# Two of 80 gathered chunks loaded row by row from two engines, and the last node tiles of each layer regrouped

## The edit

PERIOD goes from 6 to 5. In each period of 80 chunks SyncE loads one chunk row by row and ScalarE loads another one, 5 iterations later; ScalarE's rows are issued between its steps of a tile. The indices of a tile's share of rows, 25 or 26, are read into registers at once. In layer 1 the last three iterations work off one tile more; in layer 2 tiles 96 and 97 are normalised, turned and stored together. The output batches are 13 of 7 tiles, one of 4 and one of 3 in place of 14 of 7.

```diff
-PERIOD = 6
-BUNCH = 8
+PERIOD = 5
+    PARTS = [(b * FB, FB) for b in range(BATCHES - 1)] + [(TILES - FB, 4), (TILES - 3, 3)]
-        hrow = sb("hrow", [P, 2, W])
+        hrow = sb("hrow", [P, 4, W])
-        PIECES = (ITERS - 2) // PERIOD - 1
+        PIECES = (FULL - PERIOD * CPG) // (PERIOD * CPI) - 1
+        ASTART = PERIOD // 2 + 1
-        def piece(n, j):
+        def piece(n, j, late):
-            k = (n + 1) // (2 * PERIOD) - 1
-            return k if j == CPG - 1 and (n + 1) % (2 * PERIOD) == 0 and 1 <= k <= PIECES else 0
+            k = (n + 1 - late * PERIOD) // (2 * PERIOD) - 1
+            return k if j == CPG - 1 and (n + 1 - late * PERIOD) % (2 * PERIOD) == 0 and 1 <= k <= PIECES else 0
...
             def piece_rows(c, t):
...
-                lo, hi = m * P // PERIOD, (m + 1) * P // PERIOD
-                for e0 in range(lo, hi, BUNCH):
-                    w = min(BUNCH, hi - e0)
-                    _, at = nc.values_load_multi_w_load_instructions(
-                        hidx[0:1, k % 2, e0:e0 + w], engines=[mybir.EngineType.SP], min_val=0, max_val=N - 1,
...
+                lo, hi = share(m)
+                _, at = nc.values_load_multi_w_load_instructions(
+                    hidx[0:1, k % 2, lo:hi], engines=[mybir.EngineType.SP], min_val=0, max_val=N - 1,
...
# ScalarE
+            def late_rows(c, i, at, fifths):
...
+                for e in range(fifths[0] * len(at) // 5, fifths[1] * len(at) // 5):
+                    act.dma_start(hrow[lo + e:lo + e + 1, 2 + k % 2, 0:width(c)],
+                                  (tab2 if c else tab1)[bass.ds(at[e], 1), :]).then_inc(ha_in[c][k % 2], 16)
...
+                for i in range(ITERS):
+                    selT_copy(2 * i, 0)
+                    if due(i - 3):
+                        relu_mixed(i - 3)
+                    selT_copy(2 * i, 1)
+                    if due(i - 3):
+                        table_row(i - 3)
+                    at = late_nodes(0, i)
+                    late_rows(0, i, at, (0, 1))
+                    selT_copy(2 * i + 1, 0)
+                    selT_copy(2 * i + 1, 1)
+                    if due(i - 2):
+                        lift(i - 2)
+                    late_rows(0, i, at, (1, 5))
...
+                for i in range(ITERS - 1):
+                    if due(i - 4):
+                        normed_turned(i - 4)
+                    at = late_nodes(1, i)
+                    late_rows(1, i, at, (0, 2))
+                    if due(i - 3):
+                        normed(i - 3)
+                    if due(i - 4):
+                        values_out(i - 4)
+                    if due(i - 2):
+                        relu_rows(i - 2)
+                    late_rows(1, i, at, (2, 5))
...
# TensorE
+                for i, first, step in ((ITERS - 3, 6, 3), (ITERS - 2, 2, 4), (ITERS - 1, 1, 3)):
+                    for j in range(CPI):
+                        if i == ITERS - 3 and j == 2:
+                            mix(i - 3)
+                        if i == ITERS - 3 and j == 5:
+                            project(0, i - 3)
+                        if j == first:
+                            turn(0, i - 2, i % 2)
+                        if j == first + step:
+                            mix(i - 2)
+                        if j == first + 2 * step + (i == ITERS - 3):
+                            project(0, i - 2)
+                        chunk(0, 2 * i + j // CPH, j % CPH)
+                turn(0, TILES - 2, TILES % 2)
+                turn(0, TILES - 1, 1 - TILES % 2, pT[1])
+                for t in (TILES - 2, TILES - 1):
+                    mix(t)
+                    project(0, t)
...
+                turn(1, TILES - 2, TILES % 2)
+                turn(1, TILES - 1, 1 - TILES % 2, agg[0])
+                turn_normed(TILES - 3)
+                project(1, TILES - 2)
+                project_last()
+                attention_values(TILES - 3)
+                attention_last()
```

More of the change, by code:

```diff
@@ L147, in build_gnn @@
         assert X3 + KT * XW <= 2 * FB * D and XW >= D + HEADS
[L148 to L151, removed]
+        h_last = tmp[:, 0, 0:D]
+        hT_last = tsb[:, :, :].rearrange("p t (k n) -> p t k n", k=KH)
+        stats = sb("stats", [P, 2, 6])
+        mv = sb("mv", [P, 2, 2])
+        rs = sb("rs", [P, 4, 2])
+        nrm = sb("nrm", [P, 2, 2])
         flag_i = sb("flag_i", [1, 1], I32)
@@ L337, in build_gnn @@
         f_idx = [sem("f_idx0"), sem("f_idx1")]
-        f_in = [sem(f"f_in{b}") for b in range(BATCHES)]
+        f_in = [sem(f"f_in{k}") for k in range(len(PARTS))]
         f_sh = sem("f_sh")
@@ L361, in build_gnn, with fed, edges_of, share @@
         whole = FULL // P * P
-        PIECES = (ITERS - 2) // PERIOD - 1
-        assert PERIOD * CPI * (PIECES + 1) <= FULL
-        def piece(n, j):
-            k = (n + 1) // (2 * PERIOD) - 1
-            return k if j == CPG - 1 and (n + 1) % (2 * PERIOD) == 0 and 1 <= k <= PIECES else 0
+        PIECES = (FULL - PERIOD * CPG) // (PERIOD * CPI) - 1
+        ASTART = PERIOD // 2 + 1
+        assert PERIOD % 2 and PIECES * PERIOD + ASTART <= ITERS - 1
+        def piece(n, j, late):
+            k = (n + 1 - late * PERIOD) // (2 * PERIOD) - 1
+            return k if j == CPG - 1 and (n + 1 - late * PERIOD) % (2 * PERIOD) == 0 and 1 <= k <= PIECES else 0
+        def fed(n, j):
+            return piece(n, j, 0) > 0 or piece(n, j, 1) > 0
+        def edges_of(k, late):
+            return (((k + 1) * 2 + late) * PERIOD * CPG - 1) * P
+        def share(m):
+            return m * P // PERIOD, (m + 1) * P // PERIOD
         def landed(H):
-            return 16 * sum(min(CPG, C - n % HALVES * CPG) - (piece(n % HALVES, CPG - 1) > 0)
+            return 16 * sum(min(CPG, C - n % HALVES * CPG) - fed(n % HALVES, CPG - 1)
                             for n in range(H % PORTIONS, H + 1, PORTIONS))
-        def filled(c, k):
-            return c * len(range(2 - k % 2, PIECES + 1, 2)) + (k + 1) // 2
         def cols(t):
@@ L489, in fast_output, with load_part, store_part @@
             def fast_output():
-                sp.wait_ge(g_agg, 2 * HALVES)
[L491 to L501, removed]
+                def load_part(k):
+                    t, n = PARTS[k]
+                    sp.dma_start(obr[:, k % OB, 0:n, :], xres[t * P:(t + n) * P, :].rearrange("(t p) d -> p t d", p=P))\
+                      .then_inc(f_res[k % OB], 16)
+                def store_part(k):
+                    t, n = PARTS[k]
+                    whole = n - (t + n == TILES)
+                    sp.dma_start(out[t * P:(t + whole) * P, :].rearrange("(t p) d -> p t d", p=P),
+                                 obr[:, k % OB, 0:whole, :]).then_inc(f_out[k % OB], 16)
+                    if whole < n:
+                        sp.dma_start(out[(TILES - 1) * P:N, :], obr[0:LAST, k % OB, whole, :]).then_inc(f_out[k % OB], 16)
+                K = len(PARTS)
+                sp.wait_ge(g_agg, 2 * HALVES)
+                for k in range(OB):
+                    load_part(k)
+                for k in range(K):
+                    sp.wait_ge(f_ob, k + 1)
+                    store_part(k)
+                    n = k - 1 + OB
+                    if k >= 1 and n < K:
+                        if sum(PARTS[n]) > TILES - AR:
                             sp.wait_ge(c2_r, 16 * TILES + 16)
                         sp.wait_ge(f_out[n % OB], 16 * (n // OB))
-                        load_res(n, n % OB, obr)
+                        load_part(n)
                 for q in range(OB):
-                    sp.wait_ge(f_out[q], 16 * (len(range(q, BATCHES, OB)) + (q == (BATCHES - 1) % OB)))
+                    sp.wait_ge(f_out[q], 16 * (len(range(q, K, OB)) + (q == (K - 1) % OB)))
             def load_self(c, t):
@@ L524, in piece_rows @@
                 if m == 0:
-                    sp.wait_ge(h_idx[k % 2], 16 * filled(c, k))
+                    sp.wait_ge(hs_idx, 16 * (c * PIECES + k))
                     n = c * HALVES + (k - 1) * 2 * PERIOD
@@ L528, in piece_rows @@
                         sp.wait_ge(g_agg, n)
-                lo, hi = m * P // PERIOD, (m + 1) * P // PERIOD
-                for e0 in range(lo, hi, BUNCH):
-                    w = min(BUNCH, hi - e0)
-                    _, at = nc.values_load_multi_w_load_instructions(
-                        hidx[0:1, k % 2, e0:e0 + w], engines=[mybir.EngineType.SP], min_val=0, max_val=N - 1,
[L534 to L537, removed]
+                lo, hi = share(m)
+                _, at = nc.values_load_multi_w_load_instructions(
+                    hidx[0:1, k % 2, lo:hi], engines=[mybir.EngineType.SP], min_val=0, max_val=N - 1,
+                    skip_runtime_bounds_check_because="indices of edges are node numbers")
+                for e in range(lo, hi):
+                    sp.dma_start(hrow[e:e + 1, k % 2, 0:width(c)],
+                                 (tab2 if c else tab1)[bass.ds(at[e - lo], 1), :]).then_inc(hs_in[c][k % 2], 16)
```

(225 more changed lines are left out.)

68 lines of the change are left out of this document (37 added, 31 removed).

## What the kernel has to compute

```python
h = relu(layernorm(x))                              # [12500, 256]
h = h @ W_pre + b_pre
for W, b in ((W1, b1), (W2, b2)):                   # src, dst: the edges and one loop per node
    h = h @ W
    msgs = h[src] * (dinv[src] * dinv[dst])[:, None]
    h = relu(segment_sum(msgs, dst, n) + b)
x = x + h @ W_post + b_post
xt = relu(layernorm(x)) @ weight                    # 4 heads of 64
alpha = softmax(leaky_relu(al[src] + ar[dst], 0.01), axis=heads)   # al, ar: xt times attn_l, attn_r per head
tmp = einsum('nh,nhd->nd', alpha[:n], xt[dst[:n]])
out = x + tile(tmp, 4)
```

## Baseline

| | |
|---|---|
| median of 3 runs | 4242.09 us (4242.08 to 4245.43) |
| profiled execution, its span | 4242.09 us, 4240.3 us |
| granted TensorE clock, mean | 0.779 |
| busy: PE, DVE, ACT, POOL | 2761.0, 1335.6, 390.9, 3030.8 us |
| POOL idle from layer 1's last gather to layer 2's first | 32.41 us |
| POOL idle from layer 2's last gather to the first of the attention | 30.83 us |

### Its profile

One profiled execution on the slowest core, in us unless ns is written; L12 is line 12 of the kernel. 1 busy time (PEld: TensorE's weight loads), 2 busy tenths in 40 slices (PEclk: granted clock), 3 DMA queues, 4 the chain that ended last, 5 costly groups with the idle time before them and its releaser, 6 DMA issues.

```text
span 4240.3 us, 43228 instructions
## 1 busy us (share of the span) xinstructions
PE 2761.0 (65%) x10350; PEld 2194.3 (52%) x10350; DVE 1335.6 (31%) x3047; ACT 390.9 (9%) x1156; POOL 3030.8 (71%) x3210
## 2 busy tenths in 40 slices
PE   3367777767766767776756677766656666655654
PEld 2355555556555555555544456645444444544443
DVE  8422222222222222222213433333333333333348
ACT  2310000000000000000000000000000000000010
POOL 0377777777777777777667777777777777777756
PEclk8587777777778777778768877788888887778877
DMA  5444444444444444444334444444444444444436
GB/s 183 150 119 121 121 124 121 121 123 121 123 121 120 123 121 121 123 121 121 98 108 125 126 126 128 127 127 126 127 127 126 128 126 125 128 126 125 126 104 198
DMA packets 301045, 535.72 MB, mean 126 GB/s; under 512 B 80166, under 2 KB 201716, under 8 KB 300788
## 3 DMA queue, kind: packets, MB, share of 16 engines
q0 software_dynamic: 151744, 409.37, 36.2%
q1 hardware_dynamic: 149044, 123.55, 10.1%
HBM read 480.92 MB, written 51.74 MB: 126 GB/s over the span
## 4 chain that ended last, share of the span: by engine, by line
PE 62%; issue 19%; DVE 16%; POOL 2%; ACT 0%; DMA 0%; POOLq 0%; DVEq 0%; ACTq 0%
PE ps L1061 46%; DVE sel L1346 8%; DVE acc L1485 5%; PE ps L995 4%; PE ps L903 4%; PE ps L996 3%; POOL lsrc L667 2%; PE ps L897 2%; PE ps L1032 1%; PE ps L1023 1%; DVE sel L1210 1%; DVE xin L1200 1%; PE ps L1043 0%; PE ps L920 0%; PE ps L921 0%
## 5 line engine op out<-in xcount | busy, mean ns | idle before, releaser
L667 POOL DMA_INDIRECT big<-tab,idx x3096 | 2929.7, 946 | 1133.7 <-issue 1130.4
L1061 PE MATMUL ps<-big,sel 128*128 128x257 f32 (+1 forms) x6212 | 2037.0, 479 | 1226.8 <-issue 1085.7
L1061 PEld LDWEIGHTS ps<-big,sel 128*128 128x128 f32 x6212 | 1429.2, 243 | 1588.9 <-issue 1194.8
L1485 DVE SCALAR_TENSOR_TENSOR acc<-ps,here,acc 128x257 f32<-128x257 f32 (+1 forms) x392 | 190.1, 485 | 2756.4 <-PE ps L1061 2756.2
L1346 DVE TENSOR_TENSOR sel<-rel,ps 128x1024 f32<-128x1024 f32 x392 | 474.4, 1211 | 0.0
L995 PE MATMUL ps<-xin,Wc 128*128 128x128 f32 x784 | 205.9, 412 | 1.3 <-ACT xin L759 1.3
L995 PEld LDWEIGHTS ps<-xin,Wc 128*128 128x128 f32 x784 | 182.3, 303 | 37.6 <-issue 16.7
L1485 DVE SCALAR_TENSOR_TENSOR acc<-ps,beyond,acc 128x257 f32<-128x257 f32 (+1 forms) x392 | 186.6, 476 | 0.0
L766 ACT ACTIVATE xin<-ps,b_c 128x128 f32<-128x128 f32 x196 | 61.2, 363 | 1060.3 <-PE ps L996 1060.3
L996 PE MATMUL ps<-xin,bc_row 1*128 1x128 f32 x392 | 140.6, 455 | 0.0
L667 POOL DMA_INDIRECT lsrc<-ltab,idx x98 | 93.1, 950 | 60.4 <-DMA ltab<-lcol 30.8
(11 more groups left out here) (165 smaller groups left out, 1458.7 us busy)
## 6 DMA issues: line engine op xcount, KB each, us to landing
big<-tab,idx POOLq DMA_INDIRECT x3096, 2.8
hrow<-tab SPq DMA_DIRECT2D x1920, 1.0 KB
hrow<-tab SPq DMA_DIRECT2D x1920, 1.0 KB
tab<-big SPq DMA_DIRECT2D x14, 910.0 KB, 5.2
acc<-tab SPq DMA_DIRECT2D x98, 130.0 KB, 2.4
tab<-tsb SPq DMA_DIRECT2D x98, 128.0 KB, 2.6
acc<-tab SPq DMA_DIRECT2D x98, 128.0 KB, 4.0
xres<-acc SPq DMA_DIRECT2D x98, 128.0 KB
```

What stands on the lines that cost most here:

```text
L667: return pool.indirect_dma_start(out=to, out_offset=None, in_=table, in_offset=bass.IndirectOffsetOnAxis(ap=index, axis=0))
L1061: ins = pe.matmul(sums[H % SUMS][:, 0:n_c], sel[:, H % RING * CPH + j, :], x_j, start=(j == 0), stop=(j == CPH - 1))
L1485: dve.scalar_tensor_tensor(out=row(T, wide), in0=sums[H % SUMS][:, 0:wide], scalar=mask[:, n:n + 1], in1=row(T, wide), op0=ALU.mult, op1=A ...
```

## Timing with the edit

Change in run time: -1.5%.

The change made the kernel faster: 4181.02 us (median of 6 runs, 4176.96 to 4185.03) against 4242.12 us before, a ratio of 0.9853 with a 95% interval of 0.9841 to 0.9866. The median fell by 61.1 us.

A forecast was written before the change was run, and what follows sets the result against it. The prediction took GpSimd's issuing of gathers, 1.25 us each, to bound the kernel, with the two turnovers also on the path. Gains of 52 + 8 + 9 + 2 = 71 us gave 4172 us, between 4154 and 4196 us.

The forecast's parts named there:

- The gathers: GpSimd in both layers: 42 of 3096 gathers fewer at 1.25 us each, 52 us gained.
- The turnover between the layers: GpSimd's 32.4 us standstill after layer 1: tile 95 comes ahead of the last chunk, about 8 us gained.
- The turnover ahead of the attention: GpSimd's 30.8 us standstill after layer 2: tile 95 drawn forward, tiles 96 and 97 share a round, 9 us gained.
- The last batch: End of the kernel: a last output batch of 3 tiles in place of 7, about 2 us gained.
- The sum: Whole kernel: gathers, two turnovers and last batch, 52 + 8 + 9 + 2 = 71 us gained.
- The rival: ScalarE's rows cost 0.65 us or more, or the queues hold each other up: 4440 us; chance of slower 0.09.
- fewer reads: SyncE's row loads: at most 15 us of a 19.5 us tile, shortened by fewer reads of the index registers.
- the other half of the rival: SyncE's and ScalarE's queues hold each other up, ScalarE's tile turn becomes 21 us: 4440 us; chance of slower 0.09.

## Looking back

### Why the prediction was right, and which of its terms were off

**The cause.** GpSimd issues a gather every 1.25 us (0.95 us of work and 0.30 us to the next) almost without a pause in either layer, and the change takes 42 of 3096 gathers from it. That carries the gain: with the row loads alone, and all else as before, the span fell from 4240.3 to 4191.2 us, 49.1 of the 64.5 us that the whole change gained (by medians on one chip, 53.7 of some 62.5 us); without any row loads, but with the regrouped tiles at the turnovers, the kernel took 4277.3 us, 26.1 us more than the kernel before on the same chip. 36 gathers more or less moved the time by 43.8 us when SyncE had carried them and by 44.7 us when ScalarE had.

**The gathers.** Forecast: 42 times 1.25 us, 52 us. The stretches of gathers became 50.5 us shorter. The count and the pace were as forecast (3054 gathers, mean 947 ns after 946 ns); in layer 2 a few more gathers took 0.05 to 0.3 us longer, so it gave 24.6 us in place of 26.2.

**The turnover between the layers.** Forecast: one round of a tile less, about 8 us. GpSimd's idle time fell from 32.4 to 25.0 us, by 7.4 us.

**The turnover ahead of the attention.** This is the term that was mis-sized: 9 us forecast, 5.5 us measured. The forecast counted rounds of tiles only: two rounds of 6.1 us less, and some 3 us of longer work in the round that the last two tiles share. From the turning of the last tiles to their attention values it took 19.4 us before and 12.65 us after, which is 6.7 us less; the shared round was 5.5 us longer, not 3. Three things beside the rounds were not seen. The last rows that GpSimd fetched were summed 2.4 us sooner. Tile 95, drawn forward, put its normalisation on VectorE ahead of the very last two additions: TensorE's last sum ended at 4020.60 us, the addition began at 4022.75 us, and the turning of the last tiles began 3.1 us after that sum, 0.95 us before the change: 2.1 us lost. And from the copy of the attention values to the first gather of them it took 3.2 us in place of 1.7 us: 1.5 us lost. 2.4 + 6.7 - 2.1 - 1.5 is the 5.5 us. The last of these is no price of storing two tiles at once: with only the row loads added, where one tile is stored at a time, it took 3.2 us too, and with the two stored together and no row loads it took 1.8 us. So 1.5 us of the miss may be chance.

**The last batch.** Forecast: 2 us from 3 tiles in place of 7; measured 1.2 us between the first attention gather and the end. Before, VectorE still had to wait for the last values (1.04 us); after, it works without a break from the batch of 4, which starts only when the batch of 7 ahead of it is done, through the batch of 3.

**The sum.** 71 us forecast, 64.5 us by the spans, 61.1 us by the medians. The time of 4172 us was 9 us too low, within its range of 4154 to 4196 us. Beside the terms above, the last 3.4 us are no part of the program: the profiled execution lay near the lower end of its six runs.

**The rival.** The strongest way to a slower kernel was a ScalarE that can't issue 25 rows a tile beside its own steps, from 0.65 us a row. Issuing a row cost 0.37 us, but its index has to be read too: in the stretch shown, 26 rows took 15.3 us with their read, 0.59 us each. The margin was thus smaller than the 0.37 us makes it look. The forecast had priced a row at 0.57 us from SyncE, a figure that left out the first read of each tile: there, 22 rows took 14.8 us with all reads, 0.67 us each. Nor did fewer reads shorten SyncE's rows as much as hoped: after, 26 rows took 16.5 us with their read, 0.64 us each.

The rows did not quite fit between ScalarE's steps as the forecast had it: a wait of 7.6 us with nothing to wait for is the read and the first 5 rows, and the copy behind them started late. TensorE's waits for ScalarE's mixing step still came to only 8.7 us over the kernel. With the index registers read in bunches of 8, the reads took 1051 us of ScalarE in place of 773 us, most of them ahead of the mixing step, and TensorE waited 605 us for it; its waits for gathered rows fell from 1103 to 704 us, and the ratio was 0.9856 against 0.9853. ScalarE's lateness thus cost nothing, because TensorE would have waited for the gathers instead, and reading a tile's indices at once is no part of the gain.

**The queues.** That two queues of row loads would hold each other or the gathers up was the other half of the rival. SyncE's and ScalarE's loads ran side by side (10.64 us for 26 rows, 7.52 us for 20, in the same stretch), and the mean gather stayed at 947 ns. The Trainium skill, "DMA: Bandwidth & Descriptors", section "Issuing engines are not separate DMA queues", says that DMAs from all engines share the same 16 DMA engines and that a further issuing engine saves only sequencer time. The trace agrees: the DMA engines were busy for about 0.45 of a stretch of layer 1 before and 0.46 after, so their load stayed as it was, and the stretches of gathers became shorter by about the time of the 42 gathers that GpSimd no longer issues.

**What stays open.** How many chunks can be moved before the two loaders themselves set the pace was not tried. Why the last store was followed by the first attention gather after 1.7 or 1.8 us in two of the profiled executions and after 3.2 to 3.6 us in the other four, no run shows. Nor is it known why the last rows were summed 2.4 us sooner: with the row loads alone they were not.

### What to carry to other kernels

Where one engine's issuing sets the pace, count its instructions and price each at its period (work and gap to the next, not the mean work): that number times the instructions moved to idle engines was the gain to within 4%. An idle engine can carry such work even if it delays its neighbours, as long as their lateness is smaller than their wait for the limiting engine; look for waits that change their name, not for waits that appear. When the end of a stage is shortened by merging rounds, price also the longer work of the merged round, and the work that is now queued in front of the last dependent step.

### What was not expected of the hardware

A gather of 16 bytes for each of 128 edges (the attention values) takes 947 ns on GpSimd, as long as one of 1 KB for each (947 ns): in this kernel the price is that of the instruction and not of its bytes.

Executions of one program differ by more than a term of the sum: 4176.96 to 4185.03 us for the kernel after, 4268.81 to 4278.84 us for the one without rows. In the profiled executions the mean gather was 946 or 947 ns in the kernels before, after, without rows and with rows alone, and 949 ns without ScalarE's rows and with the reads in bunches; 3 ns on 3,100 gathers are 9 us. Why it differs, no run here shows.

Reading an index into a register is a cost of its own beside the row's issue. On ScalarE a read of 25 or 26 indices took 5.64 us in the median, 1.90 us at the least and 6.21 us at the most; issuing a row took 0.37 us. Reads in bunches of up to 8 came to 1051 us over the kernel, reads of a tile's share at once to 773 us. Why reads of the same size differ so much, no run here shows.
